# The store of Q goes out ahead of the loads of K in a gated cross-attention kernel

## The edit

For chunks 1 to 7, SyncE waits for Q's tiles and issues the store of Q before it waits for K's store and issues the four loads of K. Chunk 0, which stands outside the loop, keeps its order. Nothing else is changed.

```
                 if exists(i + 1):
                     save_k(i + 1)
+                    save_q(i + 1)
                     load_k(i + 1)
-                    save_q(i + 1)
                     load_q(i + 1)
```

## The program it belongs to

```
def xattn(q, k, v, Wq, bq, Wk, bk, Wv, bv, Wo, bo):      # q = layernorm(x), k = v = ctx
    Q = (q @ Wq.T + bq).reshape(bs, sl, 16, 32)
    K = (k @ Wk.T + bk).reshape(bs, sl, 16, 32)
    V = (v @ Wv.T + bv).reshape(bs, sl, 16, 32)
    score = einsum('bshd,bsgd->bshg', Q, K)
    weight = softmax(score, axis=-1)
    attn = einsum('bshg,bsgd->bshd', weight, V).reshape(bs, sl, 512)
    return attn @ Wo.T + bo
x = x + tanh(g_xattn[0]) * xattn(layernorm(x), ctx, ctx, ...)
w = weight * scale_weight[:, None]
x = x + tanh(g_ffn[0]) * (layernorm(x) @ w.T + bias)
```

## Where the time went without the edit

| what | value |
|---|---|
| median of 3 runs | 321.3 us (318.58 to 321.95) |
| the profiled execution: time, span | 320.21 us, 318.5 us |
| TensorE busy | 290.3 us, 91% |
| VectorE, ScalarE, GpSimd busy | 217.2, 141.7, 107.3 us |
| DMA queue 1, share of 16 engines | 49.5% |
| chain that ended last: TensorE, DMA, VectorE, SyncE's issues | 63%, 13%, 10%, 7% |
| stores of K and of Q, median from issue to landing | 3.8 and 3.5 us |
| loads of K and of Q, median from issue to landing | 2.9 and 2.8 us |

### Profiler output for the unedited kernel

One profiled execution on the slowest core, in us unless ns is written; L12 is line 12 of the kernel. 1 busy time (PEld: TensorE's weight loads), 2 busy tenths in 40 slices (PEclk: granted clock), 3 DMA queues, 4 the chain that ended last, 5 costly groups with the idle time before them and its releaser, 6 DMA issues.

```text
span 318.5 us, 6628 instructions
## 1 busy us (share of the span) xinstructions
PE 290.3 (91%) x2562; PEld 256.9 (81%) x2562; DVE 217.2 (68%) x321; ACT 141.7 (44%) x277; POOL 107.3 (34%) x83
## 2 busy tenths in 40 slices
PE   6399599849998999999999999999999999794995
PEld 5398499638996899888988899889988898583885
DVE  3767379924967597748775697569674873597573
ACT  4354414581259023852368034922394237604600
POOL 3500206511335331732262144433173226042522
PEclk9979979978999999999999999999999999999999
DMA  7956689455544645445551745365435334722001
GB/s 219 340 175 220 214 259 252 172 155 112 197 136 134 136 152 173 136 142 122 198 193 71 198 141 188 132 146 177 138 132 156 48 131 137 179 84 68 33 33 68
DMA packets 64596, 48.52 MB, mean 152 GB/s; under 512 B 35776, under 2 KB 53952, under 8 KB 64576
## 3 DMA queue, kind: packets, MB, share of 16 engines
q1 hardware_dynamic: 64576, 48.25, 49.5%
HBM read 31.46 MB, written 16.78 MB: 151 GB/s over the span
## 4 chain that ended last, share of the span: by engine, by line
PE 63%; DMA 13%; DVE 10%; SPq 7%; issue 3%; ACT 2%; POOL 1%; DVEq 0%; POOLq 0%
PE acc L377 50%; DMA k_scratch<-k_t 6%; PE score_ps L463 6%; PE turn_ps L406 4%; DMA q_scratch<-q_t 3%; PE attn_ps L478 3%; DVE spread L786 3%; SPq L230 2%; DMA x_norm<-x 2%; DMA q_pad<-q_scratch 2%; DVE x_norm L711 2%; DVE stats L689 2%; SPq L271 2%; SPq L256 1%; POOL rstd L921 1%
## 5 line engine op out<-in xcount | busy, mean ns | idle before, releaser
L602 ACT ACTIVATE late<-attn_ps 32x256 f32<-32x256 f32 x128 | 48.2, 376 | 24.2 <-PE attn_ps L478 18.2
L946 POOL TENSOR_TENSOR spread<-probs_t,same_token 128x1536 f32<-128x1536 f32 (+1 forms) x8 | 26.2, 3277 | 74.0 <-DVE probs_t L778 74.0
L377 PE MATMUL acc<-ctx_parts,wk_parts 128*128 128x256 f32 x384 | 49.3, 289 | 1.5 <-DVE wk_parts L675 1.5
L377 PEld LDWEIGHTS acc<-ctx_parts,wk_parts 128*128 128x128 f32 x384 | 48.6, 197 | 2.5 <-issue 2.0
L377 PE MATMUL acc<-wf_parts,x_parts 128*128 128x512 f32 (+1 forms) x192 | 44.8, 387 | 3.0 <-ACT x_parts L541 1.6
L377 PE MATMUL acc<-xa_parts,wq_parts 128*128 128x256 f32 x384 | 47.4, 283 | 0.0
L377 PEld LDWEIGHTS acc<-xa_parts,wq_parts 128*128 128x128 f32 x384 | 46.7, 192 | 0.0
L377 PE MATMUL acc<-wo_parts,xa_parts 128*128 128x512 f32 x192 | 46.6, 399 | 0.0
L377 PE MATMUL acc<-wv_parts,ctx_parts 128*128 128x512 f32 x192 | 45.7, 394 | 0.0
L377 PEld LDWEIGHTS acc<-wo_parts,xa_parts 128*128 128x128 f32 x192 | 36.3, 192 | 9.2 <-issue 1.7
L377 PEld LDWEIGHTS acc<-wf_parts,x_parts 128*128 128x128 f32 x192 | 34.7, 188 | 11.1 <-ACT x_parts L541 2.4
(11 more groups left out here) (62 smaller groups left out, 354.2 us busy)
## 6 DMA issues: line engine op xcount, KB each, us to landing
ctx_raw<-ctx_t SPq DMA_DIRECT2D x8, 512.0 KB, 4.6
x_norm<-x SPq DMA_DIRECT2D x8, 512.0 KB, 5.9
k_scratch<-k_t SPq DMA_DIRECT2D x8, 512.0 KB, 3.8
k_rows<-k_scratch SPq DMA_DIRECT2D x32, 128.0 KB, 2.9
q_scratch<-q_t SPq DMA_DIRECT2D x8, 512.0 KB, 3.5
q_pad<-q_scratch SPq DMA_DIRECT2D x32, 128.0 KB, 2.8
v_scratch<-v_or_norm SPq DMA_DIRECT2D x8, 512.0 KB, 2.8
v_keys<-v_scratch SPq DMA_DIRECT2D x8, 512.0 KB, 4.9
```

Of the source, the lines that this page charges most:

```text
L377: last = pe.matmul(dst, left(a, k), right(b, k), start=(n == 0), stop=(n == len(terms) - 1))
L602: nc.scalar.activation(attn_t[HD * q:HD * (q + 1), :, GT * t:GT * (t + 1)] .rearrange("p m (o e) -> p m o e", e=OCT), attn_ps[HD * t:HD * ...
L946: nc.gpsimd.tensor_tensor(spread[:, first:].rearrange("p o h t -> p (o h) t"), probs_t[:, first:].rearrange("p o h -> p (o h)").unsqueeze( ...
```

## Timing with the edit

The edit saved 1.1% of the run time.

| | before | after |
|---|---|---|
| median of 14 runs each | 320.95 us (317.76 to 322.67) | 317.35 us (314.04 to 320.15) |
| the profiled execution: time, span | 320.21, 318.5 us | 315.55, 313.8 us |

The ratio is 0.9887 with a 95% interval of 0.9851 to 0.9922: faster by 1.1%, or 3.6 us, give or take about 1.1 us.

A forecast was written before the change was run, and what follows sets the result against it. The prediction took TensorE to bound the middle of the kernel, with only chunks 1 and 7 waiting for Q. Gains of 2.7 + 1.5 = 4.2 us, allowing for the earlier runs' spread, gave likeliest 317.0 us, 8 in 10 between 314.4 and 319.9.

The forecast's parts named there:

- likeliest faster by over 1%: Whole kernel: faster by over 1% at 0.62, within 1% at 0.33, slower by over 1% at 0.05.
- 2.7 us in chunk 1: Chunk 1: Q's store goes out near 55.0 us instead of 60.59, so scores begin near 65.7, gaining 2.7 us.
- 1.5 us in chunk 7: Chunk 7: Q lands near 271.5 us, the keys end last at 272.14, a gain of 1.5 us passed to the end.
- none between: Chunks between 1 and 7: TensorE alone bounds them and does not wait for Q, so none of the change shows.
- last arrival: Chunk 1: Q's loads land near 65.1 us, so the K keys, laid out at 65.64, end last before the scores.
- feared delay of the K store by the Q store: Chunk 1: if the early Q store slows the K store, about 1.2 us of the gain goes.
- named way to a slower kernel: ScalarE stalls for K's loads, delaying the O layer some 0.7 us in six chunks: about 325 us; slower by over 1%: 0.05.

## Afterwards

### Why the prediction was right, and which of its terms were off

The prediction was 317.0 us, likeliest faster by over 1%; measured were 317.35 us after 320.95, a ratio of 0.9887. The sign, the place and nearly the size were right. It added two gains, 2.7 us in chunk 1 and 1.5 us in chunk 7, and none between.

**The main cause is chunk 1.** There the store of Q stood idle behind the wait for another store. SyncE issues its DMAs in program order, and in the old order the wait for the K store and the four K loads stood ahead of the Q store: Q was ready at 54.96 us, the K store landed at 58.63, and the Q store went out at 60.59. With the store moved up it went out at 54.65 and took 5.5 us to land, so it was done before the last K load was issued. With chunk 1 alone in the new order the kernel took 316.48 us beside 319.83, a ratio of 0.991, of the 0.9887 of the whole change. In six profiles with chunk 1 in the old order the scores began 9.65 to 9.90 us after the first K load; in the two with the new order 6.9 and 7.5 us. Why the K store of chunk 1 took as long as 8.4 us is argued and not tried: loads of x and of the context, 512 KB each, were issued at 49.19 and 49.71 us, just ahead of it (50.23), and the DMA engines were busy throughout the stretch from 50.00 to 55.90.

The wait itself cannot be dropped, only moved. By the Trainium skill ("DMA: Bandwidth & Descriptors", section "Two DMAs through the same engine are not ordered") the issuing engine has to wait on the first DMA's semaphore before it issues one that depends on it. The kernel does so, before and after; no run tried the K loads without the wait, so none shows what would come of it.

**The shorter wait was sized about right, and so was its last arrival.** The prediction let the scores of chunk 1 begin 2.7 us sooner, at 65.7 us; in the profile they began at 66.01, 2.40 us sooner. Counted from the first K load it is 2.79 us, and with chunk 1 alone in the new order 2.2. The prediction let K's keys end last, at 65.64, and Q's loads land at 65.1. In the trace the last Q load landed at 65.81 and the keys ended at 65.92; with chunk 1 alone in the new order it was 65.92 and 66.32. So the keys came last in both, by little, although the chain of waits names the Q load. Q's loads follow the K loads at once, and the last took 3.50 us instead of the 2.83 of before. The feared delay of the K store by the Q store does not show: it took 8.58 us to land, and 7.6 with chunk 1 alone in the new order, while the six profiles with the old order have 7.8 to 9.7.

**A term was missing: the clock.** Behind the 5.01 us idle of before, TensorE was granted 0.50, that is 1.2 of 2.4 GHz, in the scores and 0.85 in the O layer. Filling the wait with dummy matmuls, with no change to the order, brought both to 1.00, cut scores and O layer by 2.06 us, and gave a ratio of 0.994. So the wait cost more than its own length. In its profile the changed kernel got back 0.95 of those 2.06 us (0.56 and 0.96); in the profile with chunk 1 alone in the new order all of it (2.04 us). Over all executions it is rather the smaller part: the mean granted clocks average 0.972 in the kernel before, 0.984 with the wait filled, and 0.975 both in the changed kernel and with chunk 1 alone in the new order. The Trainium skill ("TensorE: Matmul & The Clock Gate", section "HAM oscillation — how this bites in real kernels") describes this: a wait for a DMA between short pieces of matmul work lets the clock fall, and the next piece starts cold. The trace agrees, with a granted 0.50 behind the 5.01 us wait for Q.

**Chunk 7 was over-sized, and its share of the time stays open.** Forecast were 1.5 us; from the Q layer of that chunk to its last attention the profile shows 1.27 us (31.32 to 30.05). K's keys were said to end last; in the trace they ended at 268.99 and the last Q load landed at 269.01, a tie. With chunk 7 alone in the new order, though, the kernel took as long as before (1.0005, 0.9967 to 1.0043), although in its profile too the stretch was 1.28 us shorter. Two things in the traces may take from this term. First, it seems to be there only when the K store lands late: in four of five profiles with the old order the K loads of chunk 7 went out 4.9 to 5.1 us after the K store, in one 2.7 us, and there the Q store left when Q was ready and the same stretch took 29.85 us, with nothing left to gain. Second, the clock sometimes falls behind the last attention: in three of the six profiles without dummy matmuls there (one of two with the new order of chunk 7, two of four without), and the end then took 2.7 us longer, more than the term. That the new order makes it fall more often is not borne out: the mean granted clocks average 0.971 with chunk 7 alone in the new order, 0.972 before. With dummy matmuls in the waits behind the last attention, chunk 7 in the new order was 1.1 us faster by the medians, with overlapping intervals. Where the 1.3 us of the profile go in the time stays open.

**The middle was right.** Chunks 2 to 6 alone in the new order gave 0.9992 (0.9959 to 1.0024), with the steps still 34.34 us apart. TensorE is busy there without a break, and Q lands long before it is asked for. The named way to a slower kernel, ScalarE standing still for K's loads in every chunk, did not come: over the whole changed kernel it waited 0.5 us for them, in chunks 1 and 3, and had begun the keys with no wait elsewhere.

**That the total came out so near is partly luck.** The profile's gain of 4.7 us splits, by the starts of TensorE's layers, into 0.4 us from ahead of the change (the V layer of chunk 1 starts at 55.49 instead of 55.90), 2.94 in chunk 1, nothing in the middle, 1.27 in chunk 7 and 0.1 behind. The 2.94 us lie close to the 2.7 forecast, but 0.95 of them are the clock, which the prediction had at nothing; the other 1.99 are the sooner start of the scores, counted from the V layer. The medians give 3.6 us in all and not 4.7; the runs of each kernel are spread over 5 and 6 us.

### What to carry to other kernels

On an engine that issues DMAs in order, look for a wait whose transfer is late, and move ahead of it whatever is already able to go; the gain is there only in stages where the bottleneck really waits for the result, and these were the first and perhaps the last of seven. Where the clock falls behind a wait of TensorE, as here, the wait is to be priced with it, and before a wait is worked away it is worth trying what filling it gives: here about half as much as the reordering (a ratio of 0.994 beside 0.9887), for three lines. And an experiment should be measured from the event that gates the wait, here the first K load; from there to the scores it took 9.65 to 9.90 us in all six profiles with the old order, while the stretch from TensorE's V layer to its next Q layer scattered between 28.1 and 31.1 us in the five of them without the filled wait.

### What the runs showed of the hardware

- The clock fell behind waits of 1.14 and 1.64 us at the end of the kernel in some executions and not in others of the same code around it: 8 FFN matmuls took 3.78 us at a granted 0.50 (1.2 GHz), or 2.11 us at 1.00 (2.4 GHz). With the waits filled they took 2.11 and 2.13 us in the two profiles, too few to show that the filling held the clock. The window of the kernel with chunk 7 alone in the new order, over these matmuls (columns as in the windows above):

```profile
294.00:297.80 3.80, 3.78 (x9) 2.90 (x10) 1.15 (x2) 0.00 (x0) 2.77 (x4) 0.50 0.00 0
```

- The 512 KB store of K of chunk 7 landed after 4.6 to 5.0 us in seven profiles and after 2.6 us in one (the kernel with the wait of chunk 1 filled), with the same transfers issued ahead of it. What decides it was not found.
